# Head and attention stage laid out anew: scores by row groups of heads, relaid inputs, mask added by TensorE

### What does this kernel compute?

```python
x  = rotate_pairs(x, theta, phi)                  # 4-component rotation by two angles
emb = silu(sin_emb(t)) @ W_ada + b_ada            # scale, shift: 512 each
x  = ln(x) * (1 + scale) + shift
q, k, v = x @ Wq + bq, x @ Wk + bk, x @ Wv + bv   # 16 heads x 32
s  = q / sqrt(32) @ k.T + bias[16, 512, 512]      # 16.8 MB of bias per element
s  = where(mask, -inf, s)
x  = x + softmax(s) @ v @ Wo + bo
x  = x + gelu2((ln(x) * g2 + beta2) @ W1 + b1) @ W2 + b2
x  = adapter(x); x = ln(x)                        # chosen expert, down, mix, up
out = grid_step(x)                                # finite differences along both axes
```

### What does the change do?

What it does: (1) x, the mask table, the bias, Wq and Wk are laid out on the host in the order in which they are loaded (a step's bias is one contiguous row of 8 KB per partition), and the small tables travel in one transfer. (2) The conditioning is summed as columns (32 products of one column) rather than as rows, and is applied after x is turned. (3) Scores of a step are made for all four heads together: 3 x 4 products of 32 rows each, the four heads on four row groups of the array and in four banks; the stacks and their transfers are gone. (4) The mask is added by TensorE in all 64 units. (5) The bias has six slots; the work between the units is placed anew by a table of steps. The feed forward is the same but for waits on W1's parts.

```diff
-SLOTS = 4
-RING = SLOTS * GH
-ON_POOL = range(3, UNITS, 2)
+SLOTS = 6
+RING = SLOTS * GH
+MASKS_FROM, POOL_HEADS = 2, ()
+V_AT = ((0, 0),), ((0, 1),), ((1, 0), (1, 1)), ((1, 2), (1, 3))
+QK_AT = {1: (((2, 0), (2, 1)), ((2, 3), (3, 0))), 2: (((5, 0), (5, 1)), ((6, 0), (6, 2))), 3: (((8, 0), (8, 1)), ((9, 0), (9, 1)))}
+OA_AT = (((7, 1), (10, 0), (10, 3), (11, 1)), ((12, 0), (12, 3), (13, 2), (14, 1)))
...
-                for c, out in enumerate((scale_row, shift_row)):
-                    nc.tensor.matmul(out[:, :], ones[:, :], ada_row[:, c * D:(c + 1) * D], start=True, stop=False)
                 pe.wait_ge(waved, 3)
-                for t in range(DT):
-                    pe.wait_ge(ada_in[t], 16)
-                    for c, out in enumerate((scale_row, shift_row)):
-                        last = nc.tensor.matmul(out[:, :], silu[:, t:t + 1].to_broadcast([P, P]), w_ada[:, t, c * D:(c + 1) * D],
-                                                start=False, stop=(t == DT - 1))
+                for k in range(DT):
+                    pe.wait_ge(ada_in[k], 16)
+                    for m in range(2 * DT):
+                        last = nc.tensor.matmul(ps_cond[:, m:m + 1], w_ada[:, k, m * P:(m + 1) * P], silu[:, k:k + 1],
+                                                start=(k == 0 and m == 0), stop=(k == DT - 1 and m == 2 * DT - 1))
...
-                def scores(u):
+                def scores(s):
                     g, t = s // T, s % T
-                    if u >= SCORE_BANKS:
-                        pe.wait_ge(scores_biased, u - SCORE_BANKS + 1)
-                        products = [(q_stack[g % 2][:KR, head, t * P:(t + 1) * P], k_stack[g % 2][:KR, head, :])]
...
+                    if s:
+                        pe.wait_ge(scores_biased, GH * s)
+                    for n, (i, j) in enumerate(HI_LO):
+                        for head in range(GH):
+                            rows_of = slice(head * DH, (head + 1) * DH)
+                            pooled = on_pool(s, head)
+                            product = nc.tensor.matmul(ps_s[head][:, :], queries[g % 2][i][rows_of, t * P:(t + 1) * P],
+                                                       keys[g % 2][j][rows_of, :], start=(n == 0), stop=n == 2 and pooled)
...
+                    for head in range(GH):
+                        if not on_pool(s, head):
+                            nc.tensor.matmul(ps_s[head][:, :], ident_bf[:, :], masked_add[:, t, :],
+                                             start=False, stop=True).then_inc(scores_ready, 1)
...
+                for s in range(STEPS):
+                    scores(s)
+                    if s >= 2:
+                        context(s - 2)
+                        spread(s - 2)
+                    for i in range(GH):
+                        if s:
+                            turn(s - 1, i)
+                        jobs(s, i)
```

VectorE's order in a step is now:

```diff
+                for s in range(STEPS):
+                    others(s, -1)
+                    for i in range(GH):
+                        bias_and_max(s, i)
+                        if i == 1 and s:
+                            take_turned(s - 1, 1)
+                        if i == 2 and s:
+                            invert(s - 1)
+                        if i == GH - 1:
+                            spoil(s)
+                            if s >= 2:
+                                take_ctx(s - 2)
+                        others(s, i)
```

More of the change, by code:

```diff
@@ L77 @@
 ENDS = (1, LAST, 2, 0)
-JOB_X, JOB_Q0, JOB_K0 = 0, T, T + 1
-JOB_V = T + 4
-JOB_QK = JOB_V + T
+HX = T // 2
+SCORE_BANKS = 3
+SLOTS = 6
+RING = SLOTS * GH
+SLOTS_X, SLOTS_ROT, SLOTS_FULL = RING - 3 * GH, RING - 2 * GH, RING - GH
+FULL_ON_VECTOR, LO_ON_VECTOR = (3, 2, 0), (2, 3, 1)
+X_ORDER = (2, 0, 3, 1)
+JOB_Q0, JOB_K0 = 0, 1
+JOB_V = (2, 3, 4, 5)
+JOB_QK = {1: 6, 2: 10, 3: 13}
+JOB_ROWS = (8, 9)
+JOB_OA = ((12, 15, 16, 17), (18, 19, 20, 21))
+JOB_O, JOB_H = range(22, 26), range(26, 30)
 OUTPUT_GROUPS = [range(GROUPS // 2), range(GROUPS // 2, GROUPS - 1), range(GROUPS - 1, GROUPS)]
@@ L247, in attention @@
+        bq, cond = sb("bq", [P, GROUPS]), sb("cond", [P, 2, DT])
         angle, turns, waves = (sb(n, [P, 2, 4]) for n in ("angle", "turns", "waves"))
-        unused = sb("unused", [P, 1])
         step_x, silu = sb("step_x", [P, 2]), sb("silu", [P, DT])
[L250 to L254, removed]
@@ L275, in attention @@
         ps_p = [bank(f"ps_p{i}") for i in range(2)]
[L277 to L282, removed]
+        ps_x, ps_m = bank("ps_x"), bank("ps_m")
+        ps_ctx, ps_recip = ps_x[:, 0:P], ps_x[:, P:2 * P]
+        ps_cond, ps_warm = ps_p[0][:, 0:2 * DT], ps_p[1][:, 0:P]
@@ L283, in attention @@
+        table_in, rows_in, wo_in = sem("table_in"), sem("rows_in"), sem("wo_in")
         ada_in = [sem(f"ada_in{i}") for i in range(DT)]
-        raw_in = [sem(f"raw_in{i}") for i in range(3)]
-        x_in, mask_landed = [sem(f"x_in{i}") for i in range(2)], sem("mask_landed")
+        first_in, rest_in = ([sem(f"{n}_in{i}") for i in range(2)] for n in ("first", "rest"))
+        v_in, x_landed, mask_landed = sem("v_in"), [sem(f"x_landed{i}") for i in range(2)], sem("mask_landed")
         bias_landed = [sem(f"bias_landed{i}") for i in range(SLOTS)]
@@ L303, in attention @@
         hid_filled = sem("hid_filled")
[L305 to L312, removed]
@@ L333, in in_shape, with raw_of @@
         def in_shape(bank, out):
             return bank[:, :] if len(out.shape) == 2 else bank[:, :].rearrange("p (t n) -> p t n", t=T)
[L336 to L344, removed]
+        def raw_of(q):
+            return (shared.raw, raw_b)[q % 2]
@@ L348, in _ @@
             def _(sp):
[L349 to L355, removed]
@@ new lines, in _ @@
+                sp.dma_start(rows[:, :, :], a["attention_rows"].partition_broadcast(P)).then_inc(rows_in, 16)
+                sp.dma_start(raw_q[:, 1:, :], a["wq"][:, 1:, :]).then_inc(rest_in[0], 16)
+                sp.dma_start(raw_k[:, 1:, :], a["wk"][:, 1:, :]).then_inc(rest_in[1], 16)
+                for s in range(1, STEPS):
+                    load_bias(s)
+                    if s == 5:
+                        load_w1(0)
+                    if s == 6:
+                        sp.dma_start(wo[:, :, :], a["L1_cond_Wo"].rearrange("(t p) n -> p t n", p=P)).then_inc(wo_in, 16)
+                    if s == 8:
+                        load_w1(1)
+                    if s == 10:
@@ new lines, in _ @@
+                pool.wait_ge(mask_made, T)
+                for s in range(MASKS_FROM, STEPS):
+                    for head in POOL_HEADS:
+                        masked(s, head)
+                    if s == BO_AT:
+                        add_bo()
+                    if s >= BO_AT and s - BO_AT < T:
+                        condition(s - BO_AT)
+                        residual(s - BO_AT)
+                    if s in W1_SPLIT_AT[0]:
+                        for t in range(2):
+                            rest_w1(pool, g_, 0, 2 * W1_SPLIT_AT[0].index(s) + t)
@@ L443, in _ @@
+                for t in range(DT):
+                    rest_w1(pool, g_, QUARTERS - 1, t)
                 for j in range(T):
@@ new lines, in rest_h, with others @@
+                    take_rest(JOB_H[j], 2 * GROUPS + j + 1, columns_of(h[1], j), columns_of(h[0], j))
+                def others(s, i):
+                    for n, place in enumerate(V_TAKEN):
+                        if place == (s, i):
+                            take_v(n)
+                    if (s, i) == Q_SPLIT_AT:
+                        split_rest_q()
+                    for g in range(1, GROUPS):
+                        for which, rest in enumerate((rest_q, rest_k)):
+                            if QK_TAKEN[g][which] == (s, i):
+                                rest(g)
+                    for q in range(QUARTERS):
+                        if (s, i) in W1_ROUND_AT[q]:
+                            round_w1(q, W1_ROUND_AT[q].index((s, i)))
+                        if q in (1, 2) and (s, i) in W1_SPLIT_AT[q]:
+                            rest_w1(dve, v, q, W1_SPLIT_AT[q].index((s, i)))
+                    for stage in range(EARLY_STAGES):
+                        if (s, i) in OA_TAKEN[stage]:
+                            new_x1_a(stage, OA_TAKEN[stage].index((s, i)))
@@ new lines, in _ @@
+                for t in range(T):
+                    if t == HX:
+                        convert_mask(0)
+                        convert_mask(1)
+                    act.wait_ge(mean_made, t + 1)
+                    nc.scalar.activation(x1[:, t, :], x1[:, t, :], ACT.Identity, scale=rstd[:, t:t + 1],
+                                         bias=shifted_mean[:, t:t + 1]).then_inc(x_normal, 1)
+                act.wait_ge(cond_made, 1)
+                act.wait_ge(x_turned, T)
+                for k in range(DT):
+                    if k == 2:
+                        act.wait_ge(x_full_v, 2)
```

(85 more changed lines are left out.)

645 lines of the change are left out of this document (307 added, 338 removed).

### What does the profiler show before the change?

How to read it: one execution, slowest core, us unless ns; L and a number is a source line. 1 busy time by engine, 2 the same in 40 slices (tenths; PEclk the granted TensorE clock), 3 DMA queues, 4 the chain that set the end, 5 groups by cost and what they waited for, 6 DMA issues and landing times. The chain is left out here.

```text
span 321.7 us, 5187 instructions; the slowest of 8 cores (315.9 to 321.7 us)
## 1 busy us (share of the span) xinstructions
PE 298.8 (93%) x1873; PEld 221.1 (69%) x1889; DVE 204.8 (64%) x464; ACT 153.6 (48%) x300; POOL 96.6 (30%) x95
## 2 busy tenths in 40 slices
PE   6399999999999939999999999999999999999994
PEld 6137877767777727666666579988888887787531
DVE  0396623437845547558978685179877289594694
ACT  1393632246767634656677625256566032312322
POOL 0036597005622233223245022000000002663750
PEclk9769988888888866888888888999999999999998
DMA  6799994318999991955842100387440800001103
GB/s 183 250 291 336 328 285 122 91 37 215 272 294 291 302 241 23 295 196 179 259 135 80 55 0 2 75 253 265 130 132 1 293 2 0 34 0 36 32 2 130
DMA packets 25707, 49.45 MB, mean 154 GB/s; under 512 B 3129, under 2 KB 3653, under 8 KB 25426
## 3 DMA queue, kind: packets, MB, share of 16 engines
q1 hardware_dynamic: 24818, 45.98, 47.7%
q10 hardware_dynamic: 864, 3.15, 3.0%
HBM read 41.75 MB, written 1.05 MB: 133 GB/s over the span
## 5 line engine op out<-in xcount | busy, mean ns | idle before, releaser
L547 DVE CUSTOM_DVE_ANT_0 at_probs<-shared,at_probs 128x512 f32<-128x512 f32 x64 | 44.0, 687 | 45.0 <-remote 21.4
L689 ACT ACTIVATE at_probs<-at_probs,at_neg_max 128x512 f32<-128x512 f32 x64 | 46.3, 724 | 26.4 <-DVE at_neg_max L547 26.2
L423 POOL TENSOR_TENSOR at_probs<-at_probs,at_masked_add 128x512 f32<-128x512 f32 x31 | 36.2, 1190 | 58.6 <-DMA at_probs<-in_fside_Bx16xSxS 58.6
L850 PE MATMUL at_ps_p<-padded,at_probs 128*128 128x128 f32 x256 | 45.4, 309 | 1.7 <-issue 0.2
L850 PEld LDWEIGHTS at_ps_p<-padded,at_probs 128*128 128x128 f32 x256 | 36.7, 158 | 11.1 <-issue 4.9
L698 ACT COPY at_probs_t<-at_ps_p 128x512 f32<-128x512 f32 x48 | 27.9, 581 | 33.0 <-PE at_ps_p L850 33.0
L987 PE MATMUL shared<-h_hi,weights 128*128 128x512 f32 (+1 forms) x152 | 42.2, 362 | 0.3 <-PEq L346 0.3
L1485 PE MATMUL ff_acc<-weights,ff_act_hi 128*128 128x512 f32 x128 | 42.1, 410 | 0.0
L837 PE MATMUL shared<-at_k_stack,at_q_stack 96*128 96x512 f32 x56 | 33.5, 597 | 4.8 <-issue 4.8
L987 PEld LDWEIGHTS shared<-h_hi,weights 128*128 128x128 f32 x152 | 27.3, 191 | 5.0 <-issue 0.5
L798 PE MATMUL at_ps_m<-weights 128*128 128x512 f32 x84 | 27.8, 459 | 0.0
(11 more groups left out here) (231 smaller groups left out, 529.3 us busy)
## 6 DMA issues: line engine op xcount, KB each, us to landing
at_probs<-in_fside_Bx16xSxS SPq DMA_DIRECT2D x16, 1024.0 KB, 8.9
raw<-in_L_cond_W SPq DMA_DIRECT2D x6, 1024.0 KB, 6.1
at_w_ada<-in_L_cond_W_ada ACTq DMA_DIRECT2D x4, 512.0 KB, 10.0
ff_raw<-in_L_cond_W SPq DMA_DIRECT2D x2, 1024.0 KB, 5.8
at_q_stack<-at_q_hi SPq DMA_DIRECT2D x24, 64.0 KB, 5.6
at_k_stack<-at_k_hi SPq DMA_DIRECT2D x24, 64.0 KB, 5.1
x<-in_x ACTq DMA_DIRECT2D x2, 512.0 KB, 7.0
at_probs_t<-in_L_cond_Wk SPq DMA_DIRECT2D x1, 1024.0 KB, 7.5
```

The lines of the kernel that those rows point to most:

```text
L423: g_.tensor_tensor(tile, tile, masked_add[:, s % T, :], ALU.add).then_inc(bias_masked, 1)
L547: v.tensor_tensor_reduce(tile, ps_s[u % SCORE_BANKS][:, :], tile, -1.0, 3.0e38, ALU.add, ALU.min, neg_max[s % 2][:, head:head + 1]).then_i ...
L689: nc.scalar.activation(tile, tile, ACT.Exp, scale=-1.0, bias=neg_max[s % 2][:, head:head + 1], accum_out=sums[s % 2][:, head:head + 1]).th ...
L850: last = nc.tensor.transpose(ps_p[u % 2][:, t * P:(t + 1) * P], probs[:, u % RING, t * P:(t + 1) * P], ident[:, :])
```

### What were the times without the change?

| what | value |
|---|---|
| time, two runs | 322.49 and 329.88 us |
| profiled execution: time, span of its slowest core | 323.51 us, 321.7 us |
| busy share of the span: PE, DVE, ACT, POOL | 93%, 64%, 48%, 30% |
| granted TensorE clock, 60 to 200 us | 0.74 to 0.81 of full speed |
| first scores product, first feed-forward product on the chain that ended last | 42.87 us, 205.25 us |
| 100 to 120 us: PE busy, GB/s, DMA share | 14.94 us, 274, 1.06 |
| longest single idle time of PE in 50 to 200 us (ahead of the scores) | 4.8 us |
| bias and maximum on DVE, each, x64 | 687 ns, and 81 ns to read the result |
| exponential on ACT, each, x64 | 724 ns, and 189 ns to read the sum |

### What was predicted before the run?

TensorE, busy 93% of the span, was taken to bound both changed stretches: 322.5 - 9 (head) - 5 (stop, idle) - 4 (early units) - 5 (interleaving) + 1 (waiting for reductions) gives about 300 us, range 288 to 315 us.

### Did it help?

The edit cost 3.0% of the run time.

| what | before | after |
|---|---|---|
| time, median | 323.76 us | 333.34 us |
| ratio, 95% interval | | 1.0295 [1.0246, 1.0343] |
| profiled execution, span of its slowest core | 321.7 us | 331.6 us |
| PE, DVE, ACT, POOL busy | 93, 64, 48, 30% | 88, 61, 46, 20% |

The change makes the kernel 3% slower. From the feed forward on, the slowest core takes as long as before (its two big pieces on the chain that ended last are 21.30 and 19.62 us in both), but it starts at 215.12 us and not at 205.25. The next table has medians over the eight cores of one profiled execution each.

What follows compares the result with a forecast made beforehand.

Steps and rivals of the forecast that it cites:

- 13 us off were forecast: Attention: 5 us off for the stop and idle time, 4 for early units, 5 for smoother interleaving, 1 added.
- 9 us off were forecast: Head: one-column conditioning ends about when weights land, first query and key products start sooner; scores from about 34 us.
- The step that failed: Attention: scores waiting for all four reductions of the last step show only in steps without projections; 1 us charged.
- smoother interleaving: Attention: some smoother interleaving of the work, about 5 us taken off.
- The four row groups: Attention scores: three rounds of four side-by-side products plus four masks take 1.9 us a step, against about 2.0 before.
- The stop of 4.8 us ahead of one scores product: Attention: this stop, with DMA saturated and stacks in flight, is most of 5 us idle in 100 to 120 us.
- The strongest way to the other side: Attention: row groups don't overlap, 3.2 us a step instead of 0.8, 38 us in all, near 338 us; slower 0.06.
- the extra ones: Attention: 32 extra mask products at 0.27 us cost 8.6 us and eat what the row groups give.

### Why was the prediction wrong?

The forecast was 300 us, faster with a chance of 0.89; measured were 333.3 us against 323.8, 3% slower. Of the miss of 33 us, the attention has 23 (13 us off were forecast, 10.2 us came on) and the head 8 (9 us off were forecast, 1.3 came off).

**The main cause** is that within a step TensorE, VectorE and ScalarE wait for each other in a ring. The attention stretch grew from 156.9 to 167.1 us (medians over the cores), and TensorE's idle time in it went from 4.5 to 24.1 us. With only the order changed (head 1 turned ahead of the projections and output products, the reciprocals copied after the first exponential rather than the fourth, the context taken after the second reduction) the attention took 159.5 us, where the changed kernel, run again, had 166.6: 7.1 us of the 10 lost there. The time was 325.9 us against 332.4, where the kernel before had 317.5: 6.5 of the 15 us lost in that set of runs. Another order of the same work, head 1 copied after all four reductions, made the attention 172.9 us. The 20 us of idle time that remain were not taken apart by a run; on the slowest core their longest waits are for the maxima of the last step (6.2 us) and for the one bank of projections and output products (4.5 and 2.9 us). Two other changes feed the same waits and were not run alone: the context has one bank instead of two, and all four score banks must be read before the next scores.

**The step that failed.** The forecast compared sums: VectorE has about 5 us of work a step and TensorE about 8, so making a step's scores wait for all four reductions of the last was charged 1 us and expected to show only in steps without projections. VectorE's sum was near enough (102.55 us over sixteen steps on the slowest core, 6.4 a step), but the reductions aren't done back to back. VectorE works strictly in the order of its program, and two other items stood between and ahead of them: the copy of a turned head, which waits until TensorE is through half a projection, and the context, which waits until ScalarE is through its fourth exponential. On the slowest core VectorE waited 25.1 us for turned heads and 21.1 us for the copied reciprocals. Before, scores ran up to three units ahead of the reductions, each unit let a later one go by itself, and the turned tile copied was three units old. The price is the path around the ring, not the larger of two sums: one step with a projection, at 126 us, took 10.07 us. The 5 us taken off for smoother interleaving had no row behind them, and the opposite came.

**The head.** The forecast took 9 us off, as the conditioning in one-column products was to end when its weights arrived. The weights were there by 18.8 us and the conditioning ended at 27.25, where the wide products had ended at 26.74; the first scores came 1.3 us earlier (median). The wide form took 20 instructions, 13.3 us with the four for the biases; the one-column form takes 64, and 13.8 us. Both ran mostly at a granted clock of 0.50, after TensorE had idled for 6.3 and 4.5 us; the forecast read the 9.61 us of wide products without this clock. Keeping TensorE busy up to the one-column products brought them to 9.3 us on the slowest core and the first scores 2.8 us forward (median), but the clock still fell to 0.50 during them, and the time stayed at 332.8 us against 332.4. A one-column instruction with its weight load took 0.1 us at 1.00 and 0.2 us at 0.50, while eight products of 128 columns took 1.03 us at 1.00, 0.13 us each. Columns saved in this form were not time saved. The Trainium skill, TensorEngine Tiling (Array Packing), section Instruction Overhead, says that a matmul with a free dimension of 1 has the same latency as one with 60. The trace agrees in kind, by the 0.1 and 0.13 us; no run here has a product of 60 columns.

**What held.** The four row groups run side by side: twelve score products take 0.91 us at a clock of 1.00. The forecast set against them 4 x 0.36 = 1.4 us for the four stacked ones, but 0.36 us was the shortest of the four in the step it was read from. TensorE in that step of the kernel before:

```profile
150.62 0.55 PE L837 MATMUL shared<-at_k_stack,at_q_stack 96*128 96x512 f32 x1
151.28 0.70 PE L850 MATMUL at_ps_p<-padded,at_probs 128*128 128x128 f32 x4
...
153.98 0.92 PE L837 MATMUL shared<-at_k_stack,at_q_stack 96*128 96x512 f32 x1
154.74 0.45 PE L842 MATMUL shared<-at_masked_add,at_ident_bf 128*128 128x512 bf16 x1
```

From one start to the next the four took 0.66, 0.36, 0.76 and 0.75 us, 2.5 us at 0.81, which is about 2 at full clock. So the row groups gave more than was forecast, and still the step became longer. The stop of 4.8 us ahead of one scores product is gone with the stacks, but a stop of 4.0 us for a bank of projections stands in its place. The strongest way to the other side that was named, row groups that don't overlap, did not happen; the time went to the other side by another way.

**The masks** are not what made it slower. With 28 of the 64 back on GpSimd the attention took 166.7 us against 166.6, and the kernel 335.4 us: TensorE was busy 5.4 us less and idled 3.4 us more (medians). The forecast counted the extra ones as 8.6 us of TensorE's time, which is a cost only where TensorE is what the step waits for.

**The clock** was taken to stay at 0.81. It was 0.97 in the attention of the changed kernel, and that hid a part of the loss. TensorE's busy time fell by 10.5 us, but times the clock it rose from 125 to 138 us. That is an estimate of its work at full clock, and too high where a piece ends before a wait, as the end of the pipeline counts as busy; the rise was not taken apart. It leaves the waiting, 19.6 us more, as the larger part. The higher clock can't be credited to the change: in three later sets of runs the kernel before ran at 0.92 to 0.97 over its span instead of 0.88, and had medians of 315.2 to 317.8 us instead of 323.8. Against those the changed kernel was 4.7% slower.

### What carries over to other kernels?

When a pipeline of single units is made into batches, don't compare the engines' sums per batch: walk the ring once, from one batch's first product to the next one's, through every in-order queue, and count what stands ahead of each item that another engine waits for. An engine that is in order and two thirds busy can still hold up the full one. Ask of each copy or small operation whether what it waits for is older than what stands behind it; and if it shares a bank with a later tile, moving it back moves the wait instead of removing it. And before busy times of two profiles are compared, multiply each by its clock.

### What did the runs show of the hardware?

- The granted clock in the attention was 0.82 (median) in the kernel before and 0.97 in the changed one; a 512-column product starts every 0.27 us in the first and every 0.22 us in the second. The 0.82 and the 0.81 below lie between the two levels, 0.50 (1.2 GHz) and 1.00 (2.4 GHz); what sets them stays open. TensorE idled 4.5 us in the first and 24 in the second, but in the same execution of the kernel before the feed forward ran at 1.00 with TensorE busy for 30 of 30 us (230 to 260 us), and in later sets of runs the same kernel ran at 0.92 to 0.97 over its span, where its profiled execution had 0.88. The Trainium skill, TensorE: Matmul & The Clock Gate, section Seeing it yourself, names a peak-current limit of a die with a third state at 13/16 of the clock, 81.2%. The trace agrees with the number (0.81 in every window read between 60 and 100 us before), but not with a limit that holds while dense products last, as the feed forward shows. So clocks must be read before products of two kernels are compared.
- A stop of 4.0 us at 68 us was followed by products at half the clock: six took 2.90 us instead of 1.64. On the slowest core of the changed kernel such falls recur at 160 and 168 us (0.70 and 0.65 in windows of 4 us). Here such a wait cost more than its own length. Cores of the same execution differ by up to 10 us in their spans (321.6 to 331.6), where the kernel before had 315.9 to 321.7, and the slowest core sets the time.
- TensorE was busy all the time in one run and still dropped to 0.50: with 38 warm-up products ahead there was almost no idle time between 1.6 and 18 us, from 13 us on only one-column products, and the clock was 0.96 in 16 to 18 us and 0.50 in 18 to 20 us.
